# Routed experts in tiles of unequal size, with the weights' roots on another engine

**Profile.** The page is one execution under the profiler, slowest core; times in us unless marked ns, Lnnn a source line. Parts: engine busy times, 40 slices in busy tenths (PEclk is TensorE's granted clock), DMA queues, the critical chain, the costliest instruction groups (busy, mean ns, idle before and its releaser), DMA issues. The chain is left out here.

```text
span 490.4 us, 7262 instructions
## 1 busy us (share of the span) xinstructions
PE 417.9 (85%) x2291; PEld 360.5 (74%) x2291; DVE 316.1 (64%) x594; ACT 267.2 (54%) x332; POOL 265.8 (54%) x290
## 2 busy tenths in 40 slices
PE   8799879992948992198999999999999999999940
PEld 8689779982947991186888888888888888888820
DVE  0378849599273523038878778777788878878810
ACT  1362533460332353027777777777777787777730
POOL 5027878788787887400244445554355454555554
PEclk9889997996687997599999999999999999999995
DMA  6980922817261259397689999999998999987443
GB/s 177 277 243 28 307 99 86 287 56 255 79 241 43 84 143 378 84 306 232 196 220 220 220 209 227 225 229 231 363 231 210 335 296 207 232 206 190 78 47 43
DMA packets 68127, 95.85 MB, mean 195 GB/s; under 512 B 20093, under 2 KB 49962, under 8 KB 67498
## 3 DMA queue, kind: packets, MB, share of 16 engines
q1 hardware_dynamic: 53170, 79.18, 50.6%
q0 software_dynamic: 14160, 15.87, 20.0%
q10 hardware_dynamic: 760, 0.35, 0.3%
HBM read 98.04 MB, written 31.00 MB: 263 GB/s over the span
## 5 line engine op out<-in xcount | busy, mean ns | idle before, releaser
L520 POOL DMA_INDIRECT out_x<-res,sid_sb x76 | 124.5, 1638 | 157.7 <-DMA out_x<-res,sid_sb 76.6
L983 DVE TENSOR_TENSOR act_lo<-act_full,act_hi 128x1024 fp32r<-128x1024 f32 x92 | 112.4, 1222 | 19.3 <-ACT act_full L861 10.1
L1176 DVE SCALAR_TENSOR_TENSOR scaled<-h_banks,cond_bd 128x1024 f32<-128x1024 f32 x76 | 92.9, 1223 | 39.9 <-PE h_banks L678 39.8
L678 PE MATMUL h_banks<-xc_hi,w_ring 128*128 128x512 f32 x304 | 99.3, 408 | 2.3 <-issue 0.6
L699 PE MATMUL y_banks<-act_hi,w_ring 128*128 128x512 f32 x304 | 81.9, 391 | 0.8 <-ACT act_hi L859 0.8
L859 ACT ACTIVATE act_hi<-scaled 128x1024 fp32r<-128x1024 f32 x76 | 80.1, 1054 | 2.4 <-PE y_banks L699 1.6
L498 POOL DMA_INDIRECT rows_dram<-payload,slot_idx x64 | 67.1, 1049 | 24.1 <-issue 17.1
L861 ACT ACTIVATE act_full<-scaled 128x1024 f32<-128x1024 f32 x76 | 79.8, 1050 | 0.0
L699 PEld LDWEIGHTS y_banks<-act_hi,w_ring 128*128 128x128 f32 x304 | 56.9, 188 | 13.4 <-issue 1.2
L678 PEld LDWEIGHTS h_banks<-xc_hi,w_ring 128*128 128x128 f32 x304 | 51.8, 189 | 14.9 <-issue 5.6
L678 PE MATMUL h_banks<-xc_lo,w_ring 128*128 128x512 f32 x152 | 59.5, 392 | 0.0
(11 more groups left out here) (130 smaller groups left out, 741.1 us busy)
## 6 DMA issues: line engine op xcount, KB each, us to landing
w_ring<-w_dram SPq DMA_DIRECT2D x76, 512.0 KB
cond_bd<-s_dram SPq DMA_DIRECT2D x76, 512.0 KB, 5.1
w_dram<-w_ring SPq DMA_DIRECT2D x8, 1024.0 KB, 9.3
rows_sb<-rows_dram SPq DMA_DIRECT2D x19, 256.0 KB
x_in<-in_x SPq DMA_DIRECT2D x8, 512.0 KB, 7.5
res<-in_experts_raw SPq DMA_DIRECT2D x4, 1024.0 KB
out_x<-x_in SPq DMA_DIRECT2D x8, 512.0 KB, 3.4
rows_dram<-in_pad_rows SPq DMA_DIRECT2D x5, 328.0 KB, 7.1
```

Source lines behind the costliest of these rows:

```text
L520: pool.indirect_dma_start(out, bass.IndirectOffsetOnAxis(ap=sid_sb[:, i % SID_RING, j, GROUP_SIZE:PER_GROUP], axis=0), res[:, i % 2, j * H ...
L678: last = pe.matmul(h_banks[:, s, m * BANK:(m + 1) * BANK], w, v, start=n == 0, stop=n == 2)
L983: dve.tensor_tensor(act_lo[:, s, :], act_full[:, s, :], act_hi[:, s, :].bitcast(f32), ALU.subtract).then_inc(act_lo_ready, 1)
L1176: dve.scalar_tensor_tensor(scaled[:, u % 2, :], h_banks[:, slot_of["e", n], :], 0.0, scale_ring[:, u, :], ALU.max, ALU.mult).then_inc(scal ...
```

**Old kernel.**

| | before |
|---|---|
| median of 3 runs | 494.49 us (493.44 to 496.05) |
| the profiled execution | 492.43 us, span 490.4 us |
| PE busy | 417.9 us (85%) |
| DVE busy | 316.1 us (64%) |
| ACT busy | 267.2 us (54%) |
| POOL busy | 265.8 us (54%) |
| mean granted TensorE clock | 0.924 of full |

**Computes.**

```python
scores = jax.nn.sigmoid(logits)                     # 32 experts in 4 groups of 8
_, gidx = jax.lax.top_k(group_scores, 2)            # two groups for each token
_, topi = jax.lax.top_k(masked, 8)                  # eight experts inside them
wsel = jnp.take_along_axis(scores, topi, axis=1)
wsel = wsel / wsel.sum(-1, keepdims=True) * 2.5
cw = zeros.at[tokens, topi].add(wsel)
x_lat = x @ fc1_w.T                                 # 256 -> 128
h = relu2(einsum('tl,eil->eti', x_lat, w1)) * cw.T[:, :, None]
y_lat = einsum('eti,eli->tl', h, w2)
out = x_in + relu2(x @ shared_up_w.T) @ shared_down_w.T + y_lat @ fc2_w.T
```

**Modification.** Sixteen tiles keep 512 slots, and three of 384, 256 and 128 slots follow. Each group's full blocks of 512 go to the large tiles. The rests of the four groups are ordered by size on the chip: as many of the largest as there are large tiles left over take a large tile, the others take the small ones in order. Every instruction of a tile gets the tile's size. The roots move from GpSimd to VectorE, two of their operations fused. In the engines' lists `rank`, `rest_of_weights`, `round_weights`, `store_split`, `store_shared` and `tile_table` move.

```diff
-X_TILES = SLOTS // BANK + GROUPS - 1
+BIG_TILES = SLOTS // BANK
+SMALL_TILES = GROUPS - 1
+X_TILES = BIG_TILES + SMALL_TILES
+ROWS_OF = [BT] * BIG_TILES + [BT * (GROUPS - 1 - n) // GROUPS for n in range(SMALL_TILES)]
+SIZE = [P * n for n in ROWS_OF]
+PARTS = [-(-n // 2) for n in ROWS_OF]
...
             for k in range(BATCHES):
-                roots(k)
                 scatter(k)
...
-                for j in range(BT):
+                for j in range(ROWS_OF[i]):
                     if j % 2 == 0:
-                        pool.wait_ge(res_ready, 2 * i + j // 2 + 1)
+                        pool.wait_ge(res_ready, PARTS_TO[i] + j // 2 + 1)
...
                     terms = three(w_ring[:, i % 2, u, 0, 0, e], w_ring[:, i % 2, u, 0, 1, e],
-                                  x_hi[:, i % 2, :], x_lo[:, i % 2, :])
+                                  x_hi[:, i % 2, 0:SIZE[i]], x_lo[:, i % 2, 0:SIZE[i]])
...
+            def roots(k):
+
+                dve.wait_ge(cw_ready, k + 1)
+                step(dve.tensor_scalar(clamped[:, :, :], cw[:, :, :], TINY, None, ALU.max))
+                steps_done()
+                step(dve.tensor_scalar(root[:, :, :].bitcast(i32), clamped[:, :, :].bitcast(i32), -0.5, INVERSE_ROOT,
+                                       ALU.mult, ALU.add))
+                steps_done()
+                for _ in range(ROOT_STEPS):
+                    step(dve.tensor_tensor(squared[:, :, :], root[:, :, :], root[:, :, :], ALU.mult))
+                    steps_done()
+                    step(dve.scalar_tensor_tensor(squared[:, :, :], squared[:, :, :], -0.5, clamped[:, :, :],
+                                                  ALU.mult, ALU.mult))
+                    steps_done()
+                    step(dve.scalar_tensor_tensor(root[:, :, :], squared[:, :, :], 1.5, root[:, :, :],
+                                                  ALU.add, ALU.mult))
+                    steps_done()
...
+                dve.tensor_tensor(dst[:, :, :, 0:GROUP_SIZE], by_group(cw), by_group(root), ALU.mult)\
+                    .then_inc(s_ready, 1)
...
+                step(dve.scalar_tensor_tensor(t_rest[:, :], t_n[:, :], -float(BANK), counts[:, :], ALU.mult, ALU.add))
...
+                step(dve.tensor_tensor(t_over[:, :, :], other, own, ALU.is_gt))
...
             combine_weights(0)
             rest(0)
+            roots(0)
...
-            rest_of_weights(2)
+            roots(5)
...
+            rest_of_weights(3)
+            tile_table()
             rest(10)
-            read_rank(7)
-            slot_of_token(7)
-            tile_table()
             rest(11)
```

On ScalarE the last rounding of expert weights moves behind the first shared unit of its tail:

```diff
+            latent_and_scores(7)
+            relu_shared(8)
+            square_shared(8)
             round_weights(3)
-            latent_and_scores(7)
-            for u in range(8, SHARED_UNITS):
+            for u in range(9, SHARED_UNITS):
```

More of the change, by code:

```diff
@@ L32 @@
 SCORES_RING = 4
-CW_RING = 2
 SLOTS = TOKENS * TOP_GROUPS
-X_TILES = SLOTS // BANK + GROUPS - 1
+BIG_TILES = SLOTS // BANK
[4 more added lines that the diff above has]
+PARTS = [-(-n // 2) for n in ROWS_OF]
+PARTS_TO = [sum(PARTS[:n]) for n in range(X_TILES + 1)]
+ADDS_TO = [sum(ROWS_OF[:n]) for n in range(X_TILES + 1)]
 REGION = TOKENS + BANK
@@ L67 @@
 TILE0 = TRI0 + GROUPS * GROUPS
-FIRST0 = TILE0 + X_TILES * GROUPS
-REGION0 = FIRST0 + X_TILES
-TABLE_CONSTS = REGION0 + GROUPS
+FIRST0 = TILE0 + BIG_TILES * GROUPS
+REGION0 = FIRST0 + BIG_TILES
+SMALL0 = REGION0 + GROUPS
+INDEX0 = SMALL0 + SMALL_TILES
+TABLE_CONSTS = INDEX0 + GROUPS
 T_ROW, T_GROUP, T_COL, T_NEED = (n * X_TILES for n in range(4))
@@ L139, in adaln_ffn @@
             .rearrange("q (n e) -> q n e", e=EXPERTS)[:, 0:NB, :] for n in range(4))
-        cw = s_t[:, 0, 0:CW_RING * NB * EXPERTS].rearrange("q (r n e) -> q r n e", r=CW_RING, e=EXPERTS)
-        clamped, root, squared = (s_t[:, 1, n * NB * EXPERTS:(n + 1) * NB * EXPERTS]
-                                  .rearrange("q (n e) -> q n e", e=EXPERTS) for n in range(3))
+        cw, clamped, root, squared = (s_t[:, 0, n * NB * EXPERTS:(n + 1) * NB * EXPERTS]
+                                      .rearrange("q (n e) -> q n e", e=EXPERTS) for n in range(4))
         top8 = sb("top8", [P, NB, 8])
@@ L160, in adaln_ffn @@
         t_skip = sb("t_skip", [1, GROUPS])
-        t_past = sb("t_past", [1, X_TILES, GROUPS])
-        t_jump = sb("t_jump", [1, X_TILES, GROUPS])
+        t_past = sb("t_past", [1, BIG_TILES, GROUPS])
+        t_jump = sb("t_jump", [1, BIG_TILES, GROUPS])
+        t_rest, t_rank = (sb(n, [1, GROUPS]) for n in ("t_rest", "t_rank"))
+        t_over, t_same = (sb(n, [1, GROUPS, GROUPS]) for n in ("t_over", "t_same"))
+        t_spare = sb("t_spare", [1, 1])
+        t_place = sb("t_place", [1, SMALL_TILES])
+        t_is, t_part = (sb(n, [1, SMALL_TILES, GROUPS]) for n in ("t_is", "t_part"))
         t_group = sb("t_group", [1, X_TILES])
@@ L331, in next_x @@
                 load_x(b + X_RING)
+            store_split(0)
+            load_raw(1)
             store_shared(0)
             next_x(0)
-            store_split(0)
-            load_raw(1)
-            store_shared(1)
             store_split(1)
             load_raw(2)
-            store_shared(2)
+            store_shared(1)
             store_split(2)
             load_raw(3)
+            store_shared(2)
             store_shared(3)
+            store_shared(4)
             store_split(3)
@@ L460, in set_ids @@
                     .then_inc(ids_ready, 1)
[L462 to L489, removed]
             def scatter(k):
@@ L710, in fc2 @@
                 else:
-                    pe.wait_ge(res_ready, 2 * i + part)
-                for m in range(2):
+                    pe.wait_ge(res_ready, PARTS_TO[i] + part)
+                for m in range(min(2, ROWS_OF[i] - 2 * part)):
                     cols = slice((2 * part + m) * P, (2 * part + m + 1) * P)
@@ L793, in _ @@
                         transpose_x(i + 1)
-                    if i > 0 and u in ((1, 3) if i + 1 < X_TILES else (1, 2)):
+                    if i > 0 and u % 2 == 1 and u // 2 < PARTS[i - 1]:
                         fc2(i - 1, u // 2)
@@ L797, in _ @@
                         transpose_s(i + 3)
-            for part in range(2):
+            for part in range(PARTS[X_TILES - 1]):
                 fc2(X_TILES - 1, part)
@@ L883, in round_y @@
                 if i > 0:
-                    act.wait_ge(fc2_done, 2 * i)
-                act.activation(y_hi[:, :], y_banks[:, (i % 2) * BANK:(i % 2 + 1) * BANK], ACT.Copy)\
+                    act.wait_ge(fc2_done, PARTS_TO[i])
+                act.activation(y_hi[:, 0:SIZE[i]], y_banks[:, (i % 2) * BANK:(i % 2) * BANK + SIZE[i]], ACT.Copy)\
                     .then_inc(y_hi_ready, 1)
             def copy_res(i, part):
-                act.wait_ge(fc2_done, 2 * i + part + 1)
+                act.wait_ge(fc2_done, PARTS_TO[i] + part + 1)
                 if i >= 2 and part == 0:
-                    act.wait_ge(out_added, (i - 1) * BT * DMA)
-                act.activation(res[:, i % 2, part * BANK:(part + 1) * BANK], t_banks[:, 1, :], ACT.Copy)\
+                    act.wait_ge(out_added, ADDS_TO[i - 1] * DMA)
+                n = min(2, ROWS_OF[i] - 2 * part) * H
+                act.activation(res[:, i % 2, part * BANK:part * BANK + n], t_banks[:, 1, 0:n], ACT.Copy)\
                     .then_inc(res_ready, 1)
@@ L959, in _ @@
                     store_s(i + 3)
-                if i > 0:
+                if i > 0 and PARTS[i - 1] > 1:
                     copy_res(i - 1, 1)
             round_y(X_TILES - 1)
-            for part in range(2):
+            for part in range(PARTS[X_TILES - 1]):
                 copy_res(X_TILES - 1, part)
@@ L982, in rest @@
                 s = unit % 2
-                dve.tensor_tensor(act_lo[:, s, :], act_full[:, s, :], act_hi[:, s, :].bitcast(f32),
-                                  ALU.subtract).then_inc(act_lo_ready, 1)
+                if unit < SHARED_UNITS:
+                    lo, full, hi = (t[:, s, :] for t in (act_lo, act_full, act_hi))
+                else:
+                    lo, full, hi = (pair(t, (unit - SHARED_UNITS) // PAIRS, unit) for t in (act_lo, act_full, act_hi))
+                dve.tensor_tensor(lo, full, hi.bitcast(f32), ALU.subtract).then_inc(act_lo_ready, 1)
             def add_shared(b):
@@ L1141, in tile_table @@
                 steps_done()
+                step(dve.scalar_tensor_tensor(t_rest[:, :], t_n[:, :], -float(BANK), counts[:, :], ALU.mult, ALU.add))
+                steps_done()
+                pairs = [1, GROUPS, GROUPS]
+                other = t_rest[:, :].unsqueeze(1).to_broadcast(pairs)
+                own = t_rest[:, :].unsqueeze(2).to_broadcast(pairs)
+                step(dve.tensor_tensor(t_over[:, :, :], other, own, ALU.is_gt))
+                step(dve.tensor_tensor(t_same[:, :, :], other, own, ALU.is_equal))
@@ new lines, in tile_table @@
```

(76 more changed lines are left out.)

97 lines of the change are left out of this document (51 added, 46 removed).

**After the run.** Run time went down by 3.2%.

The changed kernel takes 477.76 us (median of 4 runs, 477.4 to 481.01) against 494.85 us (4 runs, 493.44 to 496.05): ratio 0.9677, 95% interval 0.9633 to 0.9721. The forecast was 462 us, 451 to 474.

The account below looks back on a forecast made before the run. The prediction took GpSimd to pace up to the routing's end and TensorE to be full behind it. Its terms: 494.5 - 20 (tiles) - 13 (wait for slots) - 4 (tail) + 5 (small tiles) = 462 us, range 451 to 474 us.

Parts of the forecast that it names:

- all three small tiles bring weights: Last stage: three small tiles would load a group's 2 MB of weights each, part of a 5 us cost.
- The tiles' 20 us: Stage behind the routing: 1.5 tiles less at 13.33 us each save 20 us, as TensorE has no slack there.
- 4 us of the tail: End of the kernel: the last tile has one add of 1.86 us in place of four, and one part; 4 us saved.
- 5 us for small tiles: Three small tiles: short operations and the wait for their weights, while tiles get shorter, cost 5 us.
- The wait for the first slots, 13 us: Routing's end: of TensorE's 19.7 us wait for the first slots, 13 us are saved as GpSimd loses the roots.
- VectorE's 31 us of roots: First stage: roots on VectorE take about 4 us a batch, 31 us in all, mostly in its idle time.
- the moved lists, at 0 us: First stage: less ScalarE waiting for raw weights is set against what VectorE's roots cost the earlier batches: 0.
- 3 us more were forecast: Tile table: it grows by a dozen steps, 3 us.
- The rival: VectorE's 31 us delay the slots by 12 us, each small tile waits 9.5 us for weights: 510 us; slower 0.03.

**Why the prediction was right and where it was wrong.**

The main cause of the gain is the 1.5 tiles less, and with them six adds less in the chain of adds that ends the kernel: with the unequal tiles alone the kernel took 483.07 us against 494.31, 11.2 of the 17.1 us. The rest, some 5.6 us (ratio 0.9677 against 0.979), is the moved roots with their moved lists; with the roots put back on GpSimd under the moved lists the kernel took 482.23 us. The direction was right. The sum (462 us) was 16 us too good, and two of its steps failed: that the last stage is as long as TensorE's work in it, and that the roots cost nothing on VectorE while the slots come 13 us earlier. A smaller step, that all three small tiles bring weights, was wrong too.

**The tiles' 20 us, and 4 us of the tail, less 5 us for small tiles: 19 us forecast, 11.2 measured.** The forecast took the stage to have no slack on TensorE, which is right for its middle: a tile of 512 slots keeps its 13.33 us. It is wrong for the end. There GpSimd's adds to the output set the time, in a chain: 1.86 us for each add, and about 3.0 us until a tile's last add has landed, which a small tile pays like a large one. From the first add of tile 14 (of 0 to 18) to the end are 59.5 us before (430.88 to 490.4) and 47.4 after (431.83 to 479.2), 12.2 us less, of which six adds fewer are 11.2. With the last four tiles' adds left out the kernel took 461.32 us, 16.4 us less than the changed kernel (20 by the ratios), and ended with TensorE's last matmul. The prediction counted the adds of the last tile alone, as if only they outlasted TensorE. Nor did TensorE itself win 20 us: from VectorE's first step for the first tile to its last such step are 239.8 us against 247.2, as the tiles of 384 and 256 slots took 11.2 and 8.6 us where 10 and 6.7 were reckoned, and the last one ran at half the clock.

**The small tiles' weights, within the 5 us.** The forecast had all three small tiles load a group's 2 MB. Two did, the ones of 384 and 128 slots; the one of 256 found its group's weights in its buffer. The mechanism was there: behind the adds of tile 14 GpSimd waited 7.8 us in place of 5.7, and TensorE stalled and fell to half its clock. With these loads left out (4.2 MB) that step of the chain was 2.6 us shorter, and the kernel took 476.48 us, 1.3 us less by the medians and 3.9 by the ratios. It is small because the rest of the chain kept its length.

**The wait for the first slots, 13 us: the wait shrank, and most of it wasn't time won.** It fell from 19.7 to 5.0 us, by 14.7. But 11.7 us of that is TensorE arriving later, and only 3.0 us the slots coming earlier (203.78 against 206.78 us). That GpSimd without the roots would follow closely was right: its last scatter starts at 170.62 us in place of 201.70. What sets the slots then is the DMA queue's fixed list. The tile table, the padding rows, 4 MB of weights and a store stand ahead of the indices, which are issued 10.3 us earlier than before and take 9.7 us to land where they took 2.4. The queueing was named in the forecast, the list and the table ahead of it were not.

**VectorE's 31 us of roots, and the moved lists, at 0 us: the other failed step.** The number of steps and 0.32 us each were right (11 steps and the product, 153.01 to 156.9 us). That they would cost TensorE nothing was wrong. VectorE's waits of the stage before were 47.2 us, of which 24.1 us for TensorE itself, and an engine with a fixed list fills such a gap only if the work stands where the gap is. TensorE's work of the first stage ends at 198.8 us in place of 187.1, 11.7 us later, with 37.2 us of waits in place of 24.0. By the kernels that change one thing after another, 5.4 us of it are the roots' move, 3.5 the moved lists and 2.8 the tiles with the longer table, each roughly. Once on VectorE the roots' steps are on the path: without nine of the eleven the stage ended at 174.7 us and the kernel took 456.14 us, 21.6 us less for 23 us of VectorE's time, as the table and all that the queue does behind it come earlier. The tile table is 5.4 us long against 3.2 before (3 us more were forecast). TensorE did not wait at that place before the change; it did for 3.6 us with the longer table at its old place, and for 7.2 us in the changed kernel. How much another order would give back wasn't run.

**The rival**, a slower kernel at 510 us with VectorE's 31 us on the path and weights late at each small tile, had a part right: TensorE's first stage got 11.7 us longer, though the slots came 3 us earlier and not 12 later. It did not come true because the wait for the slots had almost 20 us to give, and the weights stalled TensorE for 0.9 us in all, not 9.5 at each small tile.

**What stays open.** With the roots and lists alone and all 19 tiles of 512 slots the kernel took 495.35 us, no less than before, and with the tiles alone 11.2 us less; together they gave 17.1. The changed order of tiles, which loads three more tiles' weights late in the stage (102.16 MB moved against 95.85 in the kernel with 19 full tiles), delays the adds in each and is a likely part of it. No run kept the old order with the rest of the change.

**What to carry to other kernels.**

Smaller tiles shrink only what grows with size. Where the last stage is a chain of dependent transfers, write a tile down as n times the issue plus one landing, and add up that chain to the end as well as the compute engine's; the longer sum is the better estimate of the time.

An engine at 60% busy has idle time only if nothing waits for what comes next in its list. Before moving dependent work onto it, look at who is released by the instruction behind the place where it goes: here 23 us of such work on VectorE were worth 21.6 us of the kernel.

When the engine that paced a stage is relieved, read the list of the next one in line: here GpSimd was done 31 us earlier, and a DMA queue whose indices stood behind the table and 4 MB of weights passed on 3 us of it.

Two changes that each end in the same chain need not add up: here 11.2 us won and 1.0 us lost alone were 17.1 us together. Measure them together as well.

**What the runs showed of the hardware.**

Where each float32 matmul has its own weight load, one of 128 columns is hardly faster than one of 256. Here are four groups of TensorE in the kernel without the small tiles' weights, at full clock: three matmuls of 256 columns from 438.75 to 439.11 us, 0.12 us each, and three of 128 from 447.79 to 448.12 us, 0.11 us each. (384 columns took 0.18 us and 512 took 0.23.) So the tile of 128 slots costs TensorE nearly what one of 256 does.

```profile
438.75 0.40 PE L669 MATMUL h_banks<-xc_hi,w_ring 128*128 128x256 f32 x2
...
439.11 0.40 PE L669 MATMUL h_banks<-xc_hi,w_ring 128*128 128x256 f32 x2
```

```profile
447.79 0.38 PE L669 MATMUL h_banks<-xc_hi,w_ring 128*128 128x128 f32 x2
...
448.12 0.39 PE L669 MATMUL h_banks<-xc_hi,w_ring 128*128 128x128 f32 x2
```

An accumulating indirect DMA takes GpSimd 1.55 us in most rows (up to 2.6) and 0.30 us to the next, whatever the tile; the wait for its landing was 2.9 to 3.3 us in quiet and up to 9.14 us beside the weights' traffic.

A small load behind large ones in one queue lands late: the first slots' indices took 9.5 to 9.7 us in the five kernels that issue them right behind 4 MB of weights and a store of 0.5 MB, and 2.3 to 2.5 us in the three that issue them 14 us or more later.

A short stall costs more than itself. TensorE was idle for 2.0 us in all between 440 and 450 us (5.00 - 4.62 and 5.00 - 3.35 in the changed kernel's windows), and its granted clock was 1.00 from 440 to 445 us, 0.75 from 445 to 450, a mean of its two levels, and 0.50, that is 1.2 GHz in place of 2.4, from there to the end of its work. Without the small tiles' weights it was idle for 0.2 us in those 10 us, and kept 1.00. The Trainium skill, page TensorE: Matmul & The Clock Gate, section What's actually happening, has a gate with two levels, set by how busy TensorE has lately been; the trace agrees in the levels and in the fall behind idle time. At the half clock four matmuls of 128 columns took 1.05 us (at 450.85 us), where the kernel without the small tiles' weights did them in 0.61 us (at 447.11 us).
